# Gated recurrence: the output step with four-block matrices, all four sequences of a head in one product

## The diff under test

The output step gets matrices of its own, `wideO`, 128x128 for each head, with all four sequences on the diagonal. Each of the two features is widened by four activations rather than two. A head's output takes two products over all 128 rows and 128 columns rather than four of 64 rows and 64 columns, and the two banks of the output are signalled one after the other. The order of columns in the output changes, and the projection reads them in that order. To make room, the temporaries of the inversion share memory with `kc`.

```diff
-        wideM, wideX = sb("wideM", [128, 5, H, 64]), sb("wideX", [128, 2 * H, 64])
+        wideM, wideX = sb("wideM", [128, 3, H, 64]), sb("wideX", [128, 2 * H, 64])
+        wideO = sb("wideO", [128, 2, H, 128])
...
-        tmp, wmat = sb("tmp", [128, 1024]), sb("wmat", [128, 64])
+        tmp, wmat = kc, sb("wmat", [128, 64])
...
             nc.gpsimd.memset(ll[:], 0.0)
+            nc.gpsimd.memset(wideO[:], 0.0)
             nc.gpsimd.memset(wideM[:], 0.0).then_inc(s["zero"], 1)
...
                 x = x[:, i % 2, f] if j >= 3 else x[:, i % 2, :, f, :]
+                if j in (1, 2):
+                    for b in range(TB):
+                        ins = activation(wideO[:, j - 1, :, 32 * b:32 * b + 32], x, ACT.Identity,
+                                         scale=k.const("blk32")[:, T * b:T * b + 1])
+                    ins.then_inc(s["wideM"], 1)
+                    return
                 for h in range(2):
-                    y = wideM[:, j, :, 32 * h + (16 if j >= 3 else 0):32 * h + 32]
-                    sign = 2 if j in (0, 3, 4) else 0
-                    ins = activation(y, x, ACT.Identity, scale=part[:, sign + h:sign + h + 1])
+                    y = wideM[:, (0, 1, 2)[(0, 3, 4).index(j)], :, 32 * h + (16 if j >= 3 else 0):32 * h + 32]
+                    ins = activation(y, x, ACT.Identity, scale=part[:, 2 + h:3 + h])
                 ins.then_inc(s["wideM"], 1)
...
                 for h in range(H):
-                    for r in range(2):
-                        rr = slice(64 * r, 64 * r + 64)
-                        out = k.ps[bank("B") + r][64 * (h % 2):64 * (h % 2) + 64, h // 2 * 64:h // 2 * 64 + 64]
-                        nc.tensor.matmul(out, u[rr, h * 64:(h + 1) * 64], wideM[rr, 1, slot(h), :], start=True, stop=False)
-                        mm = nc.tensor.matmul(out, ya[rr, h * 64:(h + 1) * 64], wideM[rr, 2, slot(h), :], start=False,
-                                              stop=True)
-                        if h == H - 1:
-                            mm.then_inc(s["o_mm"], 1)
+                    e = h // 2
+                    out = k.ps[bank("B") + e // 4][64 * (h % 2):64 * (h % 2) + 64, e % 4 * 128:e % 4 * 128 + 128]
+                    nc.tensor.matmul(out, u[:, h * 64:(h + 1) * 64], wideO[:, 0, slot(h), :], start=True, stop=False)
+                    mm = nc.tensor.matmul(out, ya[:, h * 64:(h + 1) * 64], wideO[:, 1, slot(h), :], start=False, stop=True)
+                    if h % 8 == 7:
+                        mm.then_inc(s["o_mm"], 1)
...
-                                          rd[:].rearrange("p (r e t) -> p e r t", r=2, e=hp)[:, p], start=(p == 0),
+                                          rd[:, p * 128:p * 128 + 128], start=(p == 0),
```

More of the change, by code:

```diff
@@ L3140, in apply @@
                         mm.then_inc(s[done], 1)
-            wide = lambda j: (lambda h: wideM[:, j, slot(h), :])
+            wide = lambda j: (lambda h: wideM[:, (0, 3, 4).index(j), slot(h), :])
             inv = lambda j: (lambda h: wideX[:, j * H + slot(h), :])
```

## What the kernel has to compute

```python
def step(carry, inp):
    S, R = carry
    q_t, k_t, v_t, a_t, aR_t, b_t, g_t = inp
    kn = k_t / jnp.maximum(jnp.linalg.norm(k_t, axis=-1, keepdims=True), 1e-12)
    pred = jnp.einsum('bhji,bhj->bhi', S, kn)
    r = jnp.clip(v_t - pred, -CLIP, CLIP)
    S = a_t[..., None] * S
    kp = jnp.einsum('bhd,bhde->bhe', kn, S)
    S = S + b_t[..., None, None] * kn[..., None] * (v_t - kp)[..., None, :]
    o = jnp.einsum('bhji,bhj->bhi', S, q_t)
    R = aR_t[..., None] * R
    kpR = jnp.einsum('bhd,bhde->bhe', kn, R)
    R = R + g_t[..., None, None] * kn[..., None] * (r - kpR)[..., None, :]
    o = o + jnp.einsum('bhji,bhj->bhi', R, q_t)
    return ((S, R), o)
_, os = jax.lax.scan(step, (S0, S0), xs)
out = jnp.moveaxis(os, 0, 1).reshape(Bs, Ts, DI) @ Wo.T
return out + residual
```

## The kernel as it stood

| what | us |
|---|---|
| median of three runs | 3167.33 |
| profiled execution: its own time | 3174.15 |
| its span in the trace | 3172.3 |
| busy in the span: TensorE, VectorE, ScalarE | 2612.6, 2138.2, 1425.9 |
| busy between 1100 and 1700 us, in the recurrence | 512.14, 518.15, 286.46 of 600 |
| granted TensorE clock there | 0.93 |
| VectorE waiting for fills (line 3354), 1100 to 1980 us | 68.1 in 45 waits |
| TensorE idle without a visible cause (issue) ahead of fills, same stretch | 52.8 in 51 waits |
| TensorE and its weight loads waiting for v ahead of the projection (line 3224), whole span | 10.0 in 11 waits |

### One profiled run, no edit

How to read it: one execution, slowest core, us unless ns; L and a number is a source line. 1 busy time by engine, 2 the same in 40 slices (tenths; PEclk the granted TensorE clock), 3 DMA queues, 4 the chain that set the end, 5 groups by cost and what they waited for, 6 DMA issues and landing times. The chain is left out here.

```text
span 3172.3 us, 120225 instructions
## 1 busy us (share of the span) xinstructions
PE 2612.6 (82%) x52165; PEld 1926.9 (61%) x52187; DVE 2138.2 (67%) x5457; ACT 1425.9 (45%) x3330; POOL 567.4 (18%) x592
## 2 busy tenths in 40 slices
PE   8977478999976788888888887769999997787735
PEld 5645365555656667676776776547776554575633
DVE  3348335777749889887988889267777666565742
ACT  4342233444453445444554443457776454464310
POOL 0000434555530000000000000010000441261025
PEclk9879687999988899999998999879999998798865
DMA  3200331111110000000000000000101003152013
GB/s 89 58 9 14 104 126 50 44 44 53 42 52 4 4 4 4 4 4 4 4 4 4 4 4 4 2 16 25 27 25 54 3 4 102 45 117 64 5 51 104
DMA packets 69932, 109.63 MB, mean 35 GB/s; under 512 B 10336, under 2 KB 55024, under 8 KB 68880
## 3 DMA queue, kind: packets, MB, share of 16 engines
q1 hardware_dynamic: 57776, 80.34, 8.0%
q0 software_dynamic: 11696, 22.40, 2.9%
HBM read 90.06 MB, written 16.51 MB: 34 GB/s over the span
## 5 line engine op out<-in xcount | busy, mean ns | idle before, releaser
L3096 PE MATMUL psum<-l1d_rw,l1d_cols 64*32 64x32 f32 (+2 forms) x20480 | 240.0, 215 | 85.9 <-issue 65.6
L3096 PEld LDWEIGHTS psum<-l1d_rw,l1d_cols 64*32 64x32 f32 x20480 | 209.3, 108 | 129.2 <-issue 104.1
L2476 POOL TENSOR_SCALAR l1xs_p<-l1xs_p,l1xs_col 128x257 f32<-128x257 f32 x256 | 233.8, 932 | 204.5 <-DVE l1xs_col L2432 204.5
L2397 ACT ACTIVATE l1xs_p<-psum,l1xs_col 128x257 f32<-128x257 f32 x256 | 119.5, 472 | 209.4 <-DVE l1xs_col L2427 203.1
L1747 POOL TENSOR_SCALAR X<-X,l1f_bias 128x512 f32<-128x512 f32 x4 | 6.3, 1589 | 1144.3 <-DMA l1f_bias<-in_l1f_bias 1144.3
L3354 DVE TENSOR_TENSOR l1d_rw<-l1d_rw,l1d_tots 128x1536 f32<-128x1536 f32 x96 | 143.2, 1491 | 72.6 <-PE psum L3096 71.6
L2870 ACT COPY l1d_ya<-psum 128x512 f32<-128x512 f32 x160 | 92.8, 590 | 197.9 <-PE psum L3136 196.7
L2439 DVE STREAM_TRANSPOSE l1xs_pt<-l1xs_p 128x288 f32<-128x288 f32 x256 | 122.4, 478 | 78.6 <-POOL l1xs_p L2476 78.5
L2692 ACT ACTIVATE l2x_p<-psum,l2x_top 128x257 f32<-128x257 f32 x256 | 120.5, 474 | 58.3 <-PE psum L2605 46.0
L3033 PE MATMUL psum<-l1d_src,l1d_wp 128*128 128x128 f32 x1024 | 138.5, 292 | 2.7 <-ACT l1d_src L2875 1.3
L2349 PE MATMUL psum<-l1xs_keys,l1xs_qx 128*32 128x257 f32 x2048 | 134.3, 396 | 3.5 <-DVE l1xs_qx L2421 1.9
(11 more groups left out here) (558 smaller groups left out, 6742.8 us busy)
## 6 DMA issues: line engine op xcount, KB each, us to landing
l2f_w<-in_l2f_w SPq DMA_DIRECT2D x16, 768.0 KB
l1xs_vals<-in_ctx_strips SPq DMA_DIRECT2D x16, 576.0 KB
l0x_ctxT<-in_ctxT SPq DMA_DIRECT2D x16, 516.0 KB, 3.7
l1xs_keys<-in_ctxT SPq DMA_DIRECT2D x16, 516.0 KB
l2x_ctxT<-in_ctxT SPq DMA_DIRECT2D x64, 129.0 KB, 2.1
l1d_wp<-in_l1d_wp SPq DMA_DIRECT2D x1, 2048.0 KB, 8.1
l2f_acc<-l2f_zero SPq DMA_DIRECT2D x8, 256.0 KB, 3.6
l2f_sums<-l2f_acc SPq DMA_DIRECT2D x8, 256.0 KB, 3.5
```

What stands on the lines that cost most here:

```text
L2397: nc.scalar.activation(p[:, t % 4, :S2], score_ps(t)[:, :S2], ACT.Exp, bias=col[:, 0, t % 4:t % 4 + 1], accum_out=col[:, 1, t % 4:t % 4 + ...
L2476: nc.gpsimd.tensor_scalar(p[:, t % 4, :S2], p[:, t % 4, :S2], col[:, 2, t % 4:t % 4 + 1], None, ALU.mult).then_inc(s["norm"], 1)
L3096: mm = nc.tensor.matmul(k.ps[bank0 + pr + e // per * 2][b * T:b * T + T, e % per * w:(e % per + 1) * w], cols[rr, 2 * n, e * 128 + b * T:e ...
```

## A guess before measuring

TensorE and VectorE were taken to drive each other once per tile, with ScalarE between. Later v added 24 us, smaller TensorE gaps might take 4 us away, giving 3187 us, range 3171 to 3203.

## Timing with the edit

Change in run time: +2.0%.

The changed kernel takes 3235.44 us (median of four runs, 3229.64 to 3235.78) against 3171.3 us for the kernel before in the same comparison: a ratio of 1.0198, 95% interval 1.0163 to 1.0233. It is slower by 2%, about three times as much as forecast.

The account below looks back on a forecast made before the run.

Parts of the forecast that it names:

- The widenings, 0.62 us each, 2.5 us per tile, ahead of the copy of v: On ScalarE, four widenings of 0.62 us each become eight, adding 2.5 us per tile before v is copied.
- The output step, half as many products but about 0.4 us longer: On TensorE, 128 instructions in 3.73 us become 64 larger ones, estimated at 4.2 us, about 0.4 us longer.
- v about 2.4 us later: Net of the added widenings and an output copy leaving that stretch, v reaches the projection about 2.4 us later.
- the 0.5 us copy that moved ahead: One output copy of about 0.5 us leaves the stretch before v, as the output's first half is signalled early.
- About 2 us in 11 tiles and 0.6 us in three, 24 us in all: Delay of v summed over tiles: about 2 us in 11, 0.6 us in three more, giving +24 us.
- Little slack, so the delay passes to both engines: The projection already waits 1.16 us for v and VectorE's add follows it, so most delay reaches TensorE and VectorE.
- 4 us back from TensorE's idle gaps: Fewer instructions, and weights arriving while TensorE waits, may take 4 us off its unexplained idle gaps.
- the forecast's way to a faster kernel: TensorE's unexplained gaps shrink more than widenings add, a tenth of its stage's instructions gone: about 3153 us; faster given 0.07.
- The shared temporaries and the cleared tile cost nothing: The smaller memory for temporaries and the tile cleared at the start were claimed to add no time.

## Review

### Why the prediction was wrong

The direction was right, and so was the work that was blamed, the widenings ahead of the copy of v; the size was not, and one of the two chains that wait for the widenings was missing. Forecast were 3187 us (3171 to 3203), measured 3235.44. The main cause of the loss is the four additional widenings on ScalarE in each round. Two of four widenings of each feature left out brings the changed kernel to 3176.77 us, a ratio to before of 1.0007; the widenings done twice in the kernel before, with its old products, give 1.0193, as the whole change does (1.0198).

- **The widenings, 0.62 us each, 2.5 us per tile, ahead of the copy of v.** This held: eight stand from 1549.17 to 1554.18 us in one round, 0.63 us each.
- **The output step, half as many products but about 0.4 us longer.** Mis-sized: in the mean of thirteen rounds it takes 5.46 us instead of 3.75, 1.7 more. At the full granted clock it takes 3.74 us after (the last two rounds), below the forecast 4.2, but 2.21 before. In a steady round its first part runs near half clock: 0.52 granted over the first 3.25 us of one. The estimate took its pace from products of another stage, whose granted clock was 0.98 (497 to 882 us), and set it against a step of 3.73 us that had itself run at 0.65. The Trainium skill, "TensorEngine Tiling (Array Packing)", section Tiling Modes, lists four independent tiles of 64x64 but two of 128x64. The trace agrees in direction, as 128 narrow instructions took 2.21 us and 64 of twice the height and width 3.74.
- **v about 2.4 us later.** Mis-sized with it: the projection starts 3.7 us later in the mean (12.15 against 8.46 us after the output step's start). That is 2.5 for the widenings and 1.7 for the output step, less the 0.5 us copy that moved ahead.
- **About 2 us in 11 tiles and 0.6 us in three, 24 us in all.** This is the step that failed most: thirteen steady rounds grew by 3.6 us in the mean (907.0 against 860.2 us; eleven grew, two were shorter), and the last two by 6.5 us together. The 0.6 us for three tiles came from no row. Three things were left out. First, the wait can cost a second time. TensorE's wait for v grew from 9.1 to 40.8 us over the thirteen rounds, and behind it, in seven of them, the granted clock over the 4 us from the projection's start was 0.50 to 0.67 (in one the projection took 3.38 us instead of 2.02; in the mean of the thirteen 2.58 instead of 2.03); before, with waits up to 1.2 us, it was 1.00 in all. The Trainium skill, "TensorE: Matmul & The Clock Gate", Part 1, says that a gate sets this clock by how busy the engine has lately been. The trace agrees in those seven rounds; in the other six the clock stayed at 1.00 behind the same wait of 3.1 us, and why is open. Second, VectorE's first store for the next tile waits for the same widenings, since they read the buffer it overwrites: its idle time there went from 16.7 to 59.7 us over the thirteen rounds, and in each the store started 0.09 us after the last widening. The trace of before had shown a round with the same 0.09 us. Third, the last two rounds, which have no fills, wait for widenings as well: with half of them left out they took 78.6 us instead of 85.6.
- **Little slack, so the delay passes to both engines.** This held, more fully than said. With the store's wait loosened the time stayed (3233.34 us), with v copied between the widenings it was 3221.71 (not clear of noise), and with both 3192.02, against 3174.18 for the kernel before: two chains leave the widenings and end together, and most of the loss came back only when both were shortened.
- **4 us back from TensorE's idle gaps.** Those ahead of the fills did shrink, from 48.2 to 42.5 us over thirteen rounds, with 32 products fewer of some 990 in a round (3%, where the forecast's way to a faster kernel spoke of a tenth); no run shows a gain in time from it.
- **The shared temporaries and the cleared tile cost nothing.** With half of the widenings the kernel has both and takes the time of before within 0.3%.

The effects don't add up. The larger products alone cost nothing measurable, the widenings alone cost everything; together they cost no more than the widenings. With the widenings alone the projection starts 2.3 us later than before (10.72 against 8.46 us after the output step's start) and takes 3.46 us in the mean instead of 2.03; in the changed kernel it starts 3.7 us later and takes 2.58. So VectorE's add to X, which waits for it, comes 3.3 and 3.9 us later. In the changed kernel the longer output step puts the widenings off, but the wait for v is the same as with the widenings alone (40.8 and 40.9 us), and the projection is slowed in 7 rounds rather than 12. That this balances the longer output step is argued from the timelines, not shown by a run of its own.

### What to carry to other kernels

Fewer, larger products are paid for by whoever builds their matrices: count that engine's work, and look in the round for everything that waits for its last instruction, the reuse of its input buffers included. Where two chains leave the same work and end together, shortening one may give little (here 2 us with the store's wait loosened and 14 us with v moved, neither clear of noise, but 43 us with both), and the profile names only the one that came last. A wait of TensorE that grows, here from at most 1.2 to 3.1 us a round, is to be priced with the products behind it, at the clock that they are then granted.

### What the runs showed of the hardware that was not expected

- Behind waits of 2.4 to 3.6 us the granted clock over the 4 us from the projection's start was between 0.50 and 0.67 in 7 of 13 rounds of the changed kernel and in 12 of 13 with the widenings alone. In the seven rounds left it stayed at 1.00, behind waits of 3.1 to 3.5 us; behind waits of at most 1.2 us it was 1.00 in all thirteen rounds of the kernel before.
- Half as many products were slower at the full clock as well: 64 instructions over 128 rows and columns took 3.74 us, 128 over 64 rows and columns 2.21 us. By the profile a small one lasted 0.22 us and one started every 0.017 us, a large one 0.27 us and every 0.058 us: the small ones overlapped more.
